# First attention with 128-wide transposes and values, two-bank scores, joined normalisation steps and new engine orders

**Trace summary.** One profiled execution on the slowest core, in us unless ns is written; L12 is line 12 of the kernel. 1 busy time (PEld: TensorE's weight loads), 2 busy tenths in 40 slices (PEclk: granted clock), 3 DMA queues, 4 the chain that ended last, 5 costly groups with the idle time before them and its releaser, 6 DMA issues.

```text
span 150.5 us, 4056 instructions
## 1 busy us (share of the span) xinstructions
PE 143.0 (95%) x1654; PEld 87.0 (58%) x1654; DVE 95.2 (63%) x235; ACT 90.7 (60%) x179; POOL 21.5 (14%) x34
## 2 busy tenths in 40 slices
PE   7899989978999899999999999999999999999992
PEld 7645656767966688546656665444456365346540
DVE  0028387782486986837585437898888089759542
ACT  3066988653268667246989373797953846288500
POOL 2001999950001304100000000000000000000000
PEclk9999999999999999999999999999999999999999
DMA  4995000000000741810000000000000001010002
GB/s 115 418 451 247 0 4 4 0 4 4 4 4 0 180 118 24 221 49 4 0 0 4 4 0 0 0 4 0 0 7 4 0 0 49 0 53 2 0 0 98
DMA packets 3393, 7.83 MB, mean 52 GB/s; under 512 B 432, under 2 KB 2608, under 8 KB 3248
## 3 DMA queue, kind: packets, MB, share of 16 engines
q1 hardware_dynamic: 3232, 7.21, 14.0%
q10 hardware_dynamic: 144, 0.38, 0.8%
HBM read 4.64 MB, written 0.74 MB: 36 GB/s over the span
## 4 chain that ended last, share of the span: by engine, by line
PE 80%; DMA 7%; POOL 3%; issue 3%; DVE 2%; SPq 2%; ACT 1%; POOLq 0%
DMA W<-wpack 7%; PE bank L599 7%; PE bank L588 7%; PE bank L461 7%; PE bank L330 6%; PE bank L449 5%; PE bank L322 4%; PE bank L450 3%; PE bank L625 3%; PE bank L633 3%; PE bank L367 3%; PE bank L607 2%; PE bank L348 2%; PE bank L359 2%; PE bank L618 2%
## 5 line engine op out<-in xcount | busy, mean ns | idle before, releaser
L330 PE MATMUL bank<-sq,W 128*128 128x360 f32 x40 | 15.4, 487 | 0.0
L884 ACT ACTIVATE rstd<-bank,eps 128x360 f32<-128x360 f32 x20 | 11.2, 558 | 5.3 <-PE bank L330 4.9
L461 PE MATMUL bank<-hid,W 128*64 128x360 f32 x64 | 13.2, 483 | 0.1
L1588 DVE TENSOR_SCALAR hid<-bank,W 128x360 f32<-128x360 f32 x21 | 12.0, 585 | 1.7 <-PE bank L588 1.3
L1406 DVE TENSOR_SCALAR hid<-bank 128x360 f32<-128x360 f32 x17 | 8.9, 531 | 6.5 <-PE bank L450 5.7
L1301 DVE TENSOR_TENSOR x<-bank,rstd 128x360 f32<-128x360 f32 x16 | 8.3, 524 | 6.5 <-ACT rstd L888 6.5
L449 PE MATMUL bank<-xs,w1s 128*128 128x360 f32 x32 | 12.1, 377 | 0.0
L999 ACT ACTIVATE e<-bank,W 128x360 f32<-128x360 f32 x16 | 8.7, 559 | 4.5 <-PE bank L599 4.3
L588 PE MATMUL bank<-x,W 64*128 64x360 f32 x64 | 11.5, 481 | 0.0
L599 PE MATMUL bank<-hid,W 128*64 128x360 f32 x64 | 11.5, 479 | 0.0
L878 ACT ACTIVATE sq<-bank 128x360 f32<-128x360 f32 x16 | 7.5, 467 | 5.0 <-PE bank L322 3.9
(11 more groups left out here) (187 smaller groups left out, 294.6 us busy)
## 6 DMA issues: line engine op xcount, KB each, us to landing
W<-wpack SPq DMA_DIRECT2D x1, 2474.0 KB, 11.2
xs<-e SPq DMA_DIRECT2D x8, 180.0 KB, 2.9
X<-xblk SPq DMA_DIRECT2D x3, 368.0 KB, 5.7
xs<-q SPq DMA_DIRECT2D x8, 90.0 KB, 2.7
out<-X SPq DMA_DIRECT2D x4, 180.0 KB, 1.9
W<-wpack SPq DMA_DIRECT2D x1, 451.0 KB, 5.2
X<-xblk ACTq DMA_DIRECT2D x1, 368.0 KB, 4.1
W<-wpack SPq DMA_DIRECT2D x1, 129.5 KB, 3.9
```

The lines of the kernel that those rows point to most:

```text
L330: mm(ps(t), w("mean"), sq[:, c, :], start=True, stop=True).then_inc(full(t), 1)
L461: last = mm(ps(t, half[h]), w("W2", m * D, D), hid[:, c % 2, h * MT + m, :], start=False, stop=(m == MT - 1))
L884: f(rstd[:, c, :], ps(t), ACT.Ln, bias=eps[:, 0:1]).then_inc(free(t), 1)
L1588: ts(hid[:, c % 2, h * EX + x, :], ps(t), w("eb1", x, 1), 0.0, ALU.add, ALU.max).then_inc(free(t), 1)
```

**Old kernel.**

| what | value |
|---|---|
| median of three runs | 151.85 us (151.57 to 154.87) |
| the profiled execution | 152.31 us, its span 150.5 us |
| TensorE products (PE) | busy 143.0 us, 95% of the span |
| TensorE weight loads (PEld) | 87.0 us, 58% |
| VectorE (DVE) | 95.2 us, 63% |
| ScalarE (ACT) | 90.7 us, 60% |
| GpSimd (POOL) | 21.5 us, 14% |
| share of PE in the chain of work that ended last | 80% |

**Reference program.**

```python
# x: 64 sequences; 45 patches ("tokens") of 64 features each after the first layer
h = layernorm(patches(x) @ W + b) * gamma + beta
u = layernorm(h)                                # first attention
q, k, v = u @ Wq + bq, u @ Wk + bk, u @ Wv + bv
a = softmax(q @ k.T / 64) @ v                   # 45 x 45 scores for each sequence
y = a @ Wl + bl
h = h + u + relu(batchnorm(y over all sequences and tokens))
h = h + relu(expert[argmax(router(layernorm(h)))](layernorm(h)))   # 32 experts, 16 hidden
u = layernorm(h)                                # second attention: linear, causal
kp, qp = phase(u), phase(u)                     # tanh, tanh, times pi
h = h + cumsum(cos/sin(kp) * (u @ vw + vb)) . cos/sin(qp) / norm
u = layernorm(h)
h = h + shared_mlp(u) + sum of the top 2 of 4 gated expert_mlp(u)
```

**Modification.** In the first attention, each chunk's scores go to two neighbouring banks (`("s", c)` and `("s+", c)`), all four quadrants in turn, and so do the weighted values (`pv`, `pv+`); readers take both banks in one instruction. Values are a full 128 x 128 product for two sequences, transposes are four 128 x 128 `transpose` instructions a chunk, and x1 and e have 64 columns for each sequence, of which 45 are used. For the last two normalisations the variance of one chunk and the centring of the next are one step of four quadrant products, and centring crosses the halves, so that later weights and flips are mirrored. The router's bias is added by a product ahead of the logits. The first layer of the shared network runs for two chunks at once. 22 of 26 filler products are gone, and the orders of all engines, the bank plan and the sharing of some evacuations between VectorE and ScalarE are new. The core of the diff:

```diff
-        bank = [ctx.enter_context(nc.psum_tensor(f"bank{i}", [P, 512], F32)) for i in range(BANKS)]
+        psum = ctx.enter_context(nc.psum_tensor("psum", [P, BANKS, 512], F32))
+        bank = [psum[:, i, :] for i in range(BANKS)]
...
+        x1_all = sb("x1", CHUNKS * CB * D)
...
+        e_all = sb("e", CHUNKS * CB * D)
+        xa, ea = (t[:, :].rearrange("p (c b n) -> p c b n", c=CHUNKS, n=D) for t in (x1_all, e_all))
+        x1, e = (t[:, 0:CHUNKS * PADW].rearrange("p (c n) -> p c n", c=CHUNKS) for t in (x1_all, e_all))
...
+        def two_banks(t):
+
+            b = plan[t][0]
+            return psum[:, b:b + 2, 0:CW // 2]
+
+        def turned_tiles(t):
+            return ps(t, n=CB * D).rearrange("p (g n) -> p g n", g=CB)[:, :, 0:TOK]
+
+        def windows(t, c, first):
+
+            return t[:, (c * CB + first) * D:(c * CB + first + 2) * D]
+
...
+        def crosses(i):
+
+            return i >= 3
+
...
-                mm(ps(t), w("center"), src[:, c, 0:CW], start=True, stop=True).then_inc(full(t), 1)
+                if not crosses(i):
+                    mm(ps(t), w("center"), src[:, c, 0:CW], start=True, stop=True).then_inc(full(t), 1)
+                    return
+                for h in range(HALVES):
+                    last = mm(ps(t, half[1 - h]), w("center", D * h, D, half[h]), src[half[h], c, 0:CW],
+                              start=True, stop=True)
+                last.then_inc(full(t), 1)
...
+            def variance_and_centre(i, a, src, c):
+
+                pe.wait_ge(sq_ready[i], a + 1)
+                evacuated(pe, (("moe", c) if i == 3 else ("ret", c)))
+                t, u = (f"var{i}", a), (f"cen{i}", c)
+                claim(pe, t)
+                claim(pe, u)
+                for h in range(HALVES):
+                    last_v = mm(ps(t, half[h]), w("mean", D * h, D, half[h]), sq[half[h], a, :], start=True, stop=True)
+                for h in range(HALVES):
+                    last_c = mm(ps(u, half[1 - h]), w("center", D * h, D, half[h]), src[half[h], c, 0:CW],
+                                start=True, stop=True)
+                last_v.then_inc(full(t), 1)
+                last_c.then_inc(full(u), 1)
 
...
-            def scores_and_values(c):
+                mm(ps(t), Wqk[:, :], xa[:, c, :, 0:TOK], start=True, stop=True).then_inc(full(t), 1)
+
+            def scores(c):
 
                 pe.wait_ge(constants, CONSTANTS)
                 evacuated(pe, ("q", c))
                 pe.wait_ge(keys_ready, c + 1)
-                claim(pe, ("s", c))
-                claim(pe, ("v", c))
-                for b in range(CB):
-                    for h in range(HALVES):
-                        last_s = mm(ps(("s", c), half[1 - h])[:, b * TOK:(b + 1) * TOK], q[half[h], c, b * TOK:b * TOK + D],
-                                    xk[half[h], c, b * TOK:(b + 1) * TOK], start=True, stop=True)
-                    for h in range(HALVES):
-                        last_v = mm(bank[plan[("v", c)][0]][half[h], b * D:(b + 1) * D], x1[half[h], c, b * TOK:b * TOK + D],
-                                    Wvl[half[h], half[h]], start=True, stop=True)
-                last_s.then_inc(full(("s", c)), 1)
-                last_v.then_inc(full(("v", c)), 1)
-
-            def turned(c, b):
-
+                pair = [("s", c), ("s+", c)]
+                for t in pair:
+                    claim(pe, t)
+                last = {}
+                for m in range(CB // 2):
+                    for h, j in ((0, 0), (1, 1), (0, 1), (1, 0)):
+                        at = (CB // 2 * j + m) * TOK
+                        last[h] = mm(ps(pair[h], half[j])[:, m * TOK:(m + 1) * TOK], q[half[h], c, at:at + D],
+                                     xk[half[h], c, at:at + TOK], start=True, stop=True)
                 for h in range(HALVES):
-                    last = mm(ps(("pt", c), half[h])[:, b * TOK:(b + 1) * TOK], e[keys[1 - h], c, b * TOK:b * TOK + D],
-                              w("ident", D * (1 - h), TOK, keys[1 - h]), start=True, stop=True)
...
+            def values(c):
+
+                pe.wait_ge(constants, CONSTANTS)
+                evacuated(pe, "fold1")
+                evacuated(pe, ("cen1", c))
+                t = ("v", c)
+                claim(pe, t)
+                for k in range(CB // 2):
+                    last = mm(bank[plan[t][0]][:, k * P:(k + 1) * P], windows(x1_all, c, 2 * k), Wvl[:, :],
+                              start=True, stop=True)
+                last.then_inc(full(t), 1)
+
+            def turn(c):
+
+                pe.wait_ge(p_ready, c + 1)
+                t = ("pt", c)
+                claim(pe, t)
+                for h in range(HALVES):
+                    for m in range(2):
+                        at = (2 * h + m) * P
+                        last = nc.tensor.transpose(bank[plan[t][0]][:, at:at + P], windows(e_all, c, h * CB // 2 + 2 * m),
+                                                   w("ident"))
+                last.then_inc(full(t), 1)
+
+            def weigh(c):
+
+                evacuated(pe, ("v", c))
+                evacuated(pe, ("pt", c))
+                pair = [("pv", c), ("pv+", c)]
+                for t in pair:
+                    claim(pe, t)
+                last = {}
+                for k in range(CB // 2):
+                    for j, h in ((0, 0), (1, 1), (0, 1), (1, 0)):
+                        at = ((2 * h + k % 2) * 2 + k // 2) * TOK
+                        last[j] = mm(ps(pair[j], half[h])[:, k * TOK:(k + 1) * TOK], v[keys[j], c, 2 * k + h, :],
+                                     pT[keys[j], c, at:at + TOK], start=True, stop=True)
+                for j in range(2):
+                    last[j].then_inc(full(pair[j]), 1)
 
             def weighed(t, b, flip):
 
...
-            def turn(c):
-                pe.wait_ge(p_ready, c + 1)
-                claim(pe, ("pt", c))
-                for b in range(CB):
-                    last = turned(c, b)
-                last.then_inc(full(("pt", c)), 1)
-
-            def weigh(c):
-                evacuated(pe, ("v", c))
-                evacuated(pe, ("pt", c))
-                claim(pe, ("pv", c))
-                for b in range(CB):
-                    last = weighed(("pv", c), b, 0)
-                last.then_inc(full(("pv", c)), 1)
-
-            def turn_and_weigh(c):
-
-                pe.wait_ge(p_ready, c + 1)
-                evacuated(pe, ("v", c - 1))
-                evacuated(pe, ("pt", c - 1))
-                claim(pe, ("pt", c))
-                claim(pe, ("pv", c - 1))
-                for b in range(CB):
-                    last_t = turned(c, b)
-                    last_p = weighed(("pv", c - 1), b, 0)
-                last_t.then_inc(full(("pt", c)), 1)
-                last_p.then_inc(full(("pv", c - 1)), 1)
-
...
+                claim(pe, t)
+                mm(ps(t, n=NT * HALVES * NE), ones[0:1, :],
+                   w("routerb", rows=slice(0, 1)).rearrange("p (o g) -> p o g", o=1).broadcast_to([1, NT, HALVES * NE]),
+                   start=True, stop=False)
...
-                              x2[:, c, i * TT:i * TT + D], w("router"), start=True, stop=True)
+                              x2[:, c, i * TT:i * TT + D], w("router"), start=False, stop=(u == NT - 1))
...
-            def shared_first(c):
-                evacuated(pe, ("cen4", c))
-                claim(pe, ("s1", c))
-                mm(ps(("s1", c)), w("sW1"), x4[:, c, 0:CW], start=True, stop=True).then_inc(full(("s1", c)), 1)
+            def shared_first(g):
+
+                for f in range(2):
+                    evacuated(pe, ("cen4", 2 * g + f))
+                quads((("s1", 2 * g), "sW1", x4), (("s1", 2 * g + 1), "sW1", x4))
...
             tokens(0)
             tokens(1)
+            tokens(2)
             variance(0, 0)
-            tokens(2)
             variance(0, 1)
-            fold_values()
+            tokens(3)
             variance(0, 2)
             centre(1, h0, 0)
+            fold_values()
+            variance(0, 3)
+            centre(1, h0, 1)
+            variance(1, 0)
             fold_query()
-            tokens(3)
-            variance(1, 0)
-            centre(1, h0, 1)
             centre(1, h0, 2)
-            variance(0, 3)
             variance(1, 1)
+            centre(1, h0, 3)
+            variance(1, 2)
             query(0)
-            variance(1, 2)
-            scores_and_values(0)
-            centre(1, h0, 3)
+            variance(1, 3)
             query(1)
+            scores(0)
+            scores(1)
+            query(2)
+            query(3)
+            values(0)
+            scores(2)
+            scores(3)
+            turn(0)
+            values(1)
+            weigh(0)
+            values(2)
+            values(3)
+            turn(1)
+            turn(2)
+            turn(3)
+            weigh(1)
+            weigh(2)
+            weigh(3)
             centre_early(0)
-            variance(1, 3)
```

(381 more changed lines are left out.)

469 lines of the change are left out of this document (204 added, 265 removed), and 59 rows, old and new, of the table held.

**Predicted.** The prediction took TensorE to bound the kernel. Joined steps 2.6, shared layer 1.5 and 3.5 up to the routed experts sum to 7.6 us, 144.3 from 151.85; new waits make it 145.0 us, range 141.0 to 149.5.

**Effect.** Run time went down by 5.5%.

| | before | after |
|---|---|---|
| time, median | 153.14 us (151.57 to 154.87) | 143.49 us (143.12 to 148.54) |
| ratio of after to before | | 0.945, 95% interval 0.9411 to 0.9489 |
| the profiled execution | 152.31 us, span 150.5 us | 143.51 us, span 141.6 us |
| TensorE products busy | 143.0 us | 133.7 us |
| VectorE, ScalarE busy | 95.2, 90.7 us | 94.6, 83.6 us |

The page of after: busy time and share of each engine, then two lines of its 40 slices.

The account below looks back on a forecast made before the run.

Parts of the forecast that it names:

- What bounds the kernel: Whole kernel: TensorE bounds it, busy 35.00 of 35.00 us from 85 to 120 us, so late work removed comes off directly.
- Joined variance and centring: Late in the kernel: four quadrant products replace two full ones in four steps, 0.64 us each, 2.6 us gained.
- Shared layer two chunks at a time: Shared network's first layer: eight instructions of 3.4 us become two quadrant sets of 1.5 us; 1.5 us gain counted.
- Up to the routed experts: Start to routed experts: fillers removed and centring in the batch-norm pause, against costs of values and bias; 3.5 us net gain.
- are worth 6.3 us: Around the first attention: removing 22 of 26 filler products, whose 52 instructions took 7.5 us, was counted at 6.3 us.
- Values as full 128-row products: First attention: 16 full 128x128 products cost about 4.6 us, where before values ran 4.7 us beside the scores.
- The router bias: Router: bias as a product adds about 1 us on TensorE and takes one VectorE step from each chunk's routing.
- New waits: Reordered queues: new waits give a little back, moving the forecast from 144.3 to 145 us.
- The strongest way to the other side: Fillers stood in waits, removal gives nothing; value and bias products add 3 us, bank waits eat late gain: 153 us; chance unstated.

**Why the prediction was right, and which step failed.**

The kernel went from 151.7 to 143.5 us (ratio 0.945), where 145.0 was forecast from three terms: 2.6 us for joined steps, 1.5 for the shared layer, 3.5 up to the routed experts, less 0.7 for new waits. The main causes are work that left TensorE late in the kernel (four joined steps, 3.0 us when undone) and an order in the first attention that lets the batch norm start 4.45 us earlier (36.36 us after 40.81).

**What bounds the kernel: right.** TensorE was busy 35.00 of 35.00 us in the late stretch before and 34.57 after, so TensorE time removed there came off the time: behind the first routed product 5.4 us went, where the first two terms came to 4.1. The limit has begun to shift: from 91.4 to 100.6 us the chain of waits of the kernel after runs on VectorE, which has 9% of that chain in place of 2%.

**Joined variance and centring, forecast 2.6 us: right, slightly low.** The forecast priced each step at two full products (1.41 us) against four quadrant products (0.77 us). With the four joined steps done apart again, as a full variance and a centring on two quadrants, the kernel took 3.0 us longer (146.46 against 143.47 us). A pair takes 0.77 us joined and 0.80 + 0.75 us apart, so the run undoes a little more than the forecast's 0.64 us a step. The page "TensorEngine Tiling (Array Packing)" of the Trainium skill, section Key Properties, says that tiles of the array work independently and can load and multiply in parallel; by that rule four quadrant products cost about as much as two, and the trace agrees: four took 0.77 us, two 0.75.

**Shared layer two chunks at a time, forecast 1.5 us: in line, its size not settled.** Undone alone it cost 1.0 us by the medians (144.48 against 143.47) and 1.4 by the ratios (0.9541 against 0.945), with a wide interval.

**Up to the routed experts, forecast 3.5 us: the total was right, its reason was not.** The traces show 3.5 us (the first routed product at 49.56 us after 53.06). The prediction had built it on the 22 fillers that go, which "are worth 6.3 us". This is the step that failed: it took the fillers' own time for a gain, and put the clock at nothing. With the same 22 fillers left out of the kernel before and nothing else changed, the kernel became 1.1% slower (153.71 against 152.12 us). The last weighted values started 1.45 us earlier, but the granted clock fell to 0.50: they took 2.06 us in place of 1.06, the batch-norm product came only 0.6 us earlier, and two centrings took 2.77 us in place of 1.48. In the 4 us in whose last part the clock fell, TensorE had been busy 2.66 us. The Trainium skill says on the page "TensorE: Matmul & The Clock Gate", Part 1, that "the default state is throttled, and activity releases the throttle"; by that rule fillers are the price of the full clock and not waste, and this trace agrees (clock 1.00 with the fillers, 0.50 without). The kernel after has few fillers and keeps 1.00: real products stand in their places, and TensorE is busy 3.86 and 4.00 of 4.00 us from 33 to 41 us, where it was 3.06 and 3.46 with the fillers before.

Counted by how far each kind of product moved TensorE's latest end on, the way to the first routed product has 5.8 us less of fillers, 2.1 more of the router's bias, 0.6 more of scores, values, transposes and weighted values, 0.3 less of waits and 0.1 less of the rest, which is the 3.5. So the fillers' time did leave, close to the 6.3 of the forecast, but only together with the new order. The 3.5 was not worked out from its items; that it came to the tenth is in part luck.

What gives the time in the attention instead is the order of the work:
- Transposes no longer wait for the copy of the chunk before. With the waits for those copies put back the kernel took 1.6 us longer (145.05), and the trace shows a copy of 0.48 us between two transposes and the batch-norm product 1.4 to 1.7 us later.
- Centring of chunks 1 to 3 runs in the batch-norm pause, a fixed chain of small steps. Moved to just ahead of the batch-norm product, it cost 1.8 us (145.26).
- The last chunk's scores ended at 27.53 us after about 30.9. Ahead of them there is no longer the alternation with the values, 1.2 us of early centring and 1.1 us of transposes. That is read from the two traces; it wasn't run alone.

**Costs inside that term.** Values as full 128-row products were forecast at 4.6 us and took 4.2. With shorter scores, transposes and weighted values, the four kinds together moved TensorE's latest end on by 10.8 us, summed over their products, against 10.2 before: the new layout by itself gave nothing on TensorE, and pays through the order that it allows. The router bias was forecast at about 1 us; it takes 2.1 us of TensorE's time. What it costs the kernel is open: without it four executions took 142.12, 144.50, 144.69 and 145.22 us, where with it three took 143.12 to 143.51 and one 148.54.

**New waits, forecast to give a little back: there, but small.** TensorE waits 1.5 us for the moved split activations and 1.3 us ahead of the last scores, where GpSimd's keys for chunk 3 end at 26.64 us. TensorE's idle time up to its last product went from 4.65 to 5.05 us.

**What caused the gain** (8.9 us between the profiled executions, 8.3 between the medians). Joined steps 3.0, centring in the pause 1.8, transposes apart from weighted values 1.6 and the paired shared layer 1.0 were each undone alone; they add up to 7.4 us, if they add at all. Each was undone in the kernel after, in a form near that of before and not the same. The rest, with the bias' cost against it, is left to the earlier scores and to the new order behind the routed experts, and was not isolated.

**The strongest way to the other side** (fillers stand in waits, 153 us) was near the truth on the fillers, most of which did stand in waits, and wrong on the outcome, as it left out what moved into the pause.

**What to carry to other kernels.**

Filler products in a chain of waits are no store of time that is had by leaving them out: find what real product can stand there, move it, and only then drop the filler, with an eye on the granted clock. When two steps are run as one to use all quadrants, each inherits the other's waits; ahead of the batch norm here, which needs all chunks, it was worth more to run all of the first kind, then all of the second. In a stretch that TensorE bounds, count what a step takes by quadrants: two 64-row products of one kind and two of another took 0.77 us here, about the time of one full product among products on quadrants (0.80 us), while two full products in a row took 1.41.

**What the runs showed of the hardware.**

- With 22 fillers left out, the clock fell without a long stop: from 33 to 37 us, where it fell, TensorE was busy 2.66 of 4.00 us and stood still for at most 0.7 us at a time. With the fillers it was busy 3.06 of 4.00 us there, stood still for up to 0.8 us, and kept 1.00. The kernel lost 1.1% of its time.
- A full product on 360 columns took 0.60 us behind another full one and 0.80 behind a product on quadrants, both in the chain of the kernel after (at 13.46 and 12.66 us); by this a change of shape costs about 0.2 us, an estimate from these two rows.
- Four 128 x 128 transposes, each one instruction, took 0.59 us in the chain of the kernel after (0.15 each), while a 128 x 128 product of two instructions took 0.22 (0.89 for the four of a chunk's values).
- A transfer of 90 KB took 2.4 to 3.9 us from issue to landing in the kernel after, and TensorE stood for up to 1.1 us on it.
